# K and V split into fp16 halves once, and DMAs filling the block-diagonal operands of seven batches, in a cross-attention and ternary FFN kernel

### Which function is being tuned?

```python
def _L0_xattn_ref(x, context, Wq, Wk, Wv, Wo, bo):
    q = (x @ Wq).reshape(B, S, HEADS, DIM_HEAD).transpose(0, 2, 1, 3)
    k = (context @ Wk).reshape(B, L, HEADS, DIM_HEAD).transpose(0, 2, 1, 3)
    v = (context @ Wv).reshape(B, L, HEADS, DIM_HEAD).transpose(0, 2, 1, 3)
    attn = jnp.einsum('bhsd,bhld->bhsl', q, k) * scale
    attn = jax.nn.softmax(attn, axis=-1)
    out = jnp.einsum('bhsl,bhld->bhsd', attn, v)
    out = out.transpose(0, 2, 1, 3).reshape(B, S, INNER)
    return out @ Wo + bo
...
def _bitlinear(x, w):   # rows to int8 steps by their maximum, weights to -1, 0, 1 by their mean
    return jnp.einsum('bsi,oi->bso', _act_quant(x), _weight_quant(w))
gate = jax.nn.silu(_bitlinear(x, w_gate))      # w_gate, w_up 2048x512, w_down 512x2048
up = _bitlinear(x, w_up)
return _bitlinear(gate * up, w_down)
...
x = x + _L0_xattn_ref(_layernorm(x, axis=-1), ctx_768, ...)
x = x + _L0_ffn_ref(_layernorm(x, axis=-1), ...)
```

### What does the change do?

`kT` and `vT` are scaled and split once, in the opening, into fp16 halves that take the place of the fp32 values in the same memory (`c_wide` and `c_lo` on GpSimd, `c_hi` on ScalarE, 128x512 at a time, through the buffer `wide`). `block_diag` on VectorE stays for batch 0. For batches 1 to 7, `load_bd` copies the halves into the diagonal blocks of `kbd` and `vbd` with two DMAs each, issued by SyncE, and `round_X` waits for these. The two operands are laid out with the halves inside. The `OPENING` lists of all five engines are written anew and reach further, to about tile 13; the first lines of two of them are shown.

```diff
...
-        kbd = sb("kbd", [P, 2, 4, P], F16)
-        vbd = sb("vbd", [P, 2, 4, P], F16)
+        kbd = sb("kbd", [P, 4, 2, P], F16)
+        vbd = sb("vbd", [P, 4, 2, P], F16)
+
+        split = [w[:, :, :].rearrange("p q n -> p (q n)").bitcast(F16).rearrange("p (q y n) -> p q y n", q=4, y=2)
+                 for w in (kT, vT)]
+        wide = MV[:, 7680:8192]
...
+        g_cw = sem("g_cw")
+        a_ch = sem("a_ch")
+        g_cl = sem("g_cl")
+        d_kb = sem("d_kb")
+        d_vb = sem("d_vb")
...
+        C_T = [60, 80]
...
         OPENING = {
             "sync": (
+                "load_ctx, load_wq, load_wk, load_bo, load_x 0, load_gate 2, load_gate 1, load_x 1, load_gate 0, "
+                "load_wv, load_x 7, load_wo, load_up 0, load_x 3, load_up 1, load_up 2, load_x 2, load_x 8, "
+                "load_gate 3, load_up 3, load_x 5, load_x 4, load_x 6, turn_x 0, turn_x 1, load_down 0, load_down "
+                "1, load_down 2, turn_p 0, load_down 3, turn_x 2, turn_p 1, turn_x 3, load_bd 1 0, turn_w 1 2, "
+                "turn_w 1 3, turn_x 4, turn_p 2, turn_x 5, turn_w 2 0, turn_q 0, turn_p 3, load_bd 2 0, turn_w 2 1, "
+                "turn_x 6, load_bd 1 1, turn_q 1, turn_p 4, turn_w 2 2, turn_x 7, turn_p 5, load_x 10, load_x 9, "
...
             "gpsimd": (
+                "constants, all_max_w 0, rstd 0 0, rstd 1 0, add_bo 0, all_max 0, all_max_w 1, c_wide 0 0, x_lo 0, "
+                "o_wide 0, o_wide 1, o_wide 2, o_wide 3, x_lo 1, o_lo 0, o_lo 1, all_max 1, rstd 2 0, add_bo 1, "
+                "o_lo 2, rstd 3 0, rstd 4 0, rstd 5 0, rstd 6 0, o_lo 3, c_lo 0 0, p_norm 0, c_wide 0 1, p_lo 0, "
+                "rstd 7 0, c_lo 0 1, c_wide 0 2, add_bo 2, rstd 8 0, x_lo 2, p_norm 1, c_lo 0 2, p_lo 1, rstd 0 1, "
+                "c_wide 0 3, add_bo 3, x_lo 3, c_lo 0 3, c_wide 1 0, add_bo 4, x_lo 4, c_lo 1 0, p_norm 2, c_wide 1 "
...
+            def load_bd(b, m):
+                dst, done = ((kbd, d_kb), (vbd, d_vb))[m]
+                eng.wait_ge(g_cl, 4 * m + 4)
+                eng.wait_ge(p_X, 8 * (b - 1) + 4 * m + 4)
+                for z in (0, 64):
+                    eng.dma_start(dst[z:z + 64, :, :, z:z + 64].rearrange("p q y l -> p (q y) l"),
+                                  split[m][z:z + 64, :, :, b * LC:(b + 1) * LC].rearrange("p q y l -> p (q y) l")
+                                  ).then_inc(done, 16)
...
+            for b in range(1, NB):
+                put(jit_at(b, 0) - (8 if b > 1 else 30), load_bd, b, 0)
+                put(jit_at(b, 3) + (6 if b > 1 else -29), load_bd, b, 1)
...
+            def c_wide(m, q):
+                n = 4 * m + q
+                eng.wait_ge(v_sk, m + 1)
+                eng.wait_ge(g_cl, n)
+                eng.tensor_scalar(wide, (kT, vT)[m][:, q, :], kf[:, m:m + 1], None, ALU.mult).then_inc(g_cw, 1)
+
+            def c_lo(m, q):
+                n = 4 * m + q
+                eng.wait_ge(a_ch, n + 1)
+                eng.tensor_tensor(split[m][:, q, 1, :], wide, split[m][:, q, 0, :], ALU.subtract).then_inc(g_cl, 1)
...
+            for m in range(2):
+                for q in range(4):
+                    put(C_T[m] + 3 * q, c_wide, m, q)
+                    put(C_T[m] + 3 * q + 1.5, c_lo, m, q)
...
+            def c_hi(m, q):
+                n = 4 * m + q
+                eng.wait_ge(g_cw, n + 1)
+                eng.wait_ge((v_kb, v_vb)[m], 4)
+                eng.activation(split[m][:, q, 0, :], wide, ACT.Copy).then_inc(a_ch, 1)
...
+            for m in range(2):
+                for q in range(4):
+                    put(C_T[m] + 3 * q + 1, c_hi, m, q)
...
-            def block_diag(b, m):
+            def block_diag(m):
                 dst, src, done = ((kbd, kT, v_kb), (vbd, vT, v_vb))[m]
                 eng.wait_ge(v_sk, m + 1)
-                if b == 0:
-                    setup_done(eng, (6, 14)[m])
-                    eng.wait_ge(g_c, 4)
-                else:
-                    eng.wait_ge(p_X, 8 * (b - 1) + 4 * m + 4)
+                setup_done(eng, (6, 14)[m])
+                eng.wait_ge(g_c, 4)
                 for z in (0, 64):
-                    eng.tensor_scalar(dst[z:z + 64, 0, :, z:z + 64], src[z:z + 64, :, b * LC:(b + 1) * LC],
+                    eng.tensor_scalar(dst[z:z + 64, :, 0, z:z + 64], src[z:z + 64, :, 0:LC],
                                       kf[z:z + 64, m:m + 1], None, ALU.mult).then_inc(done, 1)
                 for n, z in enumerate((0, 64)):
-                    eng.wait_ge(done, 4 * b + n + 1)
-                    eng.scalar_tensor_tensor(out=dst[z:z + 64, 1, :, z:z + 64],
-                                             in0=src[z:z + 64, :, b * LC:(b + 1) * LC],
-                                             scalar=kf[z:z + 64, m:m + 1], in1=dst[z:z + 64, 0, :, z:z + 64],
+                    eng.wait_ge(done, n + 1)
+                    eng.scalar_tensor_tensor(out=dst[z:z + 64, :, 1, z:z + 64], in0=src[z:z + 64, :, 0:LC],
+                                             scalar=kf[z:z + 64, m:m + 1], in1=dst[z:z + 64, :, 0, z:z + 64],
                                              op0=ALU.mult, op1=ALU.subtract).then_inc(done, 1)
...
-                put(MAX_T[m] + 1.3, block_diag, 0, m)
+                put(MAX_T[m] + 1.3, block_diag, m)
...
-                put(jit_at(b, 0) - .18 * STEP, block_diag, b, 0)
-                put(jit_at(b, 3) + (.82 * STEP if b > 1 else .05), block_diag, b, 1)
...
             def round_X(b, r):
                 n = 8 * b + r
                 bank = bank_of(n)
-                if r < 4:
-                    eng.wait_ge(v_kb, 4 * b + 4)
+                if b == 0:
+                    eng.wait_ge(v_kb if r < 4 else v_vb, 4)
                 else:
-                    eng.wait_ge(v_vb, 4 * b + 4)
+                    eng.wait_ge(d_kb if r < 4 else d_vb, 32 * b)
...
-                            mm = eng.matmul(bank[:, q * P:(q + 1) * P], wqT[:, x, q, r * P:(r + 1) * P], kbd[:, y, q, :],
+                            mm = eng.matmul(bank[:, q * P:(q + 1) * P], wqT[:, x, q, r * P:(r + 1) * P], kbd[:, q, y, :],
...
-                        mm = eng.matmul(bank[:, :], vbd[:, x, r - 4, :], wo[:, y, r - 4, :],
+                        mm = eng.matmul(bank[:, :], vbd[:, r - 4, x, :], wo[:, y, r - 4, :],
...
```

More of the change, by code:

```diff
@@ L332, in xattn_ffn @@
             "sync": (
-                "load_ctx, load_wk, load_wq, load_gate 0, load_gate 1, load_x 0, load_gate 2, load_x 1, load_wv, "
-                "load_x 2, load_wo, turn_x 0, load_gate 3, load_up 0, load_up 1, turn_x 1, load_up 2, load_x 3, "
-                "load_up 3, load_bo, load_x 4, load_x 5, turn_x 2, load_down 0, load_x 6, load_x 7, load_down 1, "
[4 rows of a table removed]
-            "gpsimd": (
[6 rows of a table removed]
-            "scalar": (
[13 rows of a table removed]
-            "vector": (
[18 rows of a table removed]
+                "load_ctx, load_wq, load_wk, load_bo, load_x 0, load_gate 2, load_gate 1, load_x 1, load_gate 0, "
+                "load_wv, load_x 7, load_wo, load_up 0, load_x 3, load_up 1, load_up 2, load_x 2, load_x 8, "
+                "load_gate 3, load_up 3, load_x 5, load_x 4, load_x 6, turn_x 0, turn_x 1, load_down 0, load_down "
[8 rows of a table added]
+            "gpsimd": (
[11 rows of a table added]
+            "scalar": (
[18 rows of a table added]
+            "vector": (
[26 rows of a table added]
             "tensor": (
                 "setup 0, setup 1, setup 2, setup 3, setup 4, setup 5, setup 6, setup 7, setup 8, setup 9, setup "
[9 rows of a table removed]
[13 rows of a table added]
         }
```

### What does the profiler show before the change?

The page is one execution under the profiler, slowest core; times in us unless marked ns, Lnnn a source line. Parts: engine busy times, 40 slices in busy tenths (PEclk is TensorE's granted clock), DMA queues, the critical chain, the costliest instruction groups (busy, mean ns, idle before and its releaser), DMA issues.

```text
span 1203.5 us, 17256 instructions
## 1 busy us (share of the span) xinstructions
PE 1102.5 (92%) x5204; PEld 509.8 (42%) x5266; DVE 1091.2 (91%) x2463; ACT 701.0 (58%) x883; POOL 429.4 (36%) x534
## 2 busy tenths in 40 slices
PE   5636889999999999999999999999999999999998
PEld 3323434444444444444444444444444444444433
DVE  4449999999999999999999999999999999999996
ACT  2336676656665665666656665656556665565544
POOL 1037623434343343334333433333333344334100
PEclk9768999999999999999999999999999999999999
DMA  7724585454453454544544555345545455444343
GB/s 279 218 71 114 120 157 101 101 93 99 108 112 85 103 105 110 97 88 105 109 96 93 103 110 106 89 94 110 107 88 104 101 114 105 97 106 81 79 92 92
DMA packets 343484, 130.65 MB, mean 109 GB/s; under 512 B 319968, under 2 KB 320480, under 8 KB 342880
## 3 DMA queue, kind: packets, MB, share of 16 engines
q1 hardware_dynamic: 343392, 129.55, 48.8%
HBM read 34.08 MB, written 16.78 MB: 42 GB/s over the span
## 4 chain that ended last, share of the span: by engine, by line
DVE 48%; PE 27%; issue 15%; DMA 4%; ACT 3%; POOL 1%; DVEq 0%; SPq 0%; ACTq 0%; POOLq 0%
PE ps L1142 13%; DVE FF L882 7%; DVE hm L886 7%; PE ps L1158 5%; DVE bns L868 4%; DVE FF L939 3%; PE ps L1082 3%; PE ps L1083 3%; PE ps L1085 3%; DVE am L940 2%; DVE den L927 2%; DMA FF<-FF 2%; DVE xr L959 2%; DVE xr L874 2%; ACT FF L666 2%
## 5 line engine op out<-in xcount | busy, mean ns | idle before, releaser
L1142 PE MATMUL ps<-wgT,FF 128*128 128x512 bf16 x1024 | 267.7, 384 | 32.3 <-DMA FF<-FF 32.1
L1142 PE MATMUL ps<-wW,FF 128*128 128x512 bf16 x1024 | 267.8, 385 | 0.0
L675 ACT ACTIVATE FF<-FF,c 128x1024 int16<-128x1024 f32 x128 | 140.0, 1141 | 178.6 <-DVE c L896 178.6
L1158 PE MATMUL ps<-wW,FF 128*128 128x512 bf16 x962 | 218.4, 379 | 5.9 <-DMA FF<-FF 2.6
L666 ACT ACTIVATE FF<-ps,sg 128x512 f32<-128x512 f32 x256 | 172.3, 675 | 20.0 <-PE ps L1142 19.2
L886 DVE TENSOR_REDUCE hm<-FF 128x1 f32<-128x512 f32 x256 | 174.2, 680 | 4.6
L882 DVE TENSOR_TENSOR FF<-FF,ps 128x512 f32<-128x512 f32 x256 | 172.3, 673 | 3.1 <-PE ps L1142 2.3
L1142 PEld LDWEIGHTS ps<-wgT,FF 128*128 128x128 bf16 x1024 | 96.5, 98 | 157.9 <-DMA FF<-FF 50.9
L544 POOL TENSOR_SCALAR ve<-mv 128x1 f32<-128x1 f32 x128 | 47.7, 373 | 306.2 <-DVE mv L869 275.5
L1142 PEld LDWEIGHTS ps<-wW,FF 128*128 128x128 bf16 x1024 | 101.2, 99 | 124.9 <-issue 6.6
L1158 PEld LDWEIGHTS ps<-wW,FF 128*128 128x128 bf16 x1024 | 99.9, 98 | 124.3 <-issue 4.5
(11 more groups left out here) (120 smaller groups left out, 1647.3 us busy)
## 6 DMA issues: line engine op xcount, KB each, us to landing
xr<-in_x SPq DMA_DIRECT2D x64, 256.0 KB, 2.8
out<-xr SPq DMA_DIRECT2D x64, 256.0 KB, 2.0
FF<-in_L_ffn_w_gate SPq DMA_DIRECT2D x4, 1024.0 KB, 11.7
wW<-in_L_ffn_w_up SPq DMA_DIRECT2D x4, 1024.0 KB, 8.9
FF<-in_L_ffn_w_down SPq DMA_DIRECT2D x4, 1024.0 KB, 5.3
FF<-FF SPq DMA_TRANSPOSE x192, 3.2
MV<-in_L_xattn_Wq SPq DMA_DIRECT2D x1, 1024.0 KB, 8.2
MV<-in_L_xattn_Wo SPq DMA_DIRECT2D x1, 1024.0 KB, 11.8
```

What stands on the lines that cost most here:

```text
L675: eng.activation(q16h[:, 1024 * z:1024 * z + 1024], h[:, t % 2, 1024 * z:1024 * z + 1024], ACT.Copy, scale=c2[:, t:t + 1]).then_inc(a_qh, 1)
L1142: mm = eng.matmul(bank[n % 2][:, :].rearrange("p (o f) -> p o f", o=4), qxT[:, i % 2, k, :], w[:, 4 * f:4 * f + 4, k, :], start=(k == 0), ...
L1158: mm = eng.matmul(y_bank(i)[:, :], hT[:, i % 2, c, :], wdT[:, c, :], start=(c == 0), stop=(c == 15))
```

### What were the times without the change?

| | |
|---|---|
| time, median of 3 runs | 1204.06 us (1202.31 to 1204.07) |
| the profiled execution | span 1203.5 us |
| TensorE (PE) busy | 1102.5 us, 92% |
| VectorE (DVE) busy | 1091.2 us, 91% |
| ScalarE (ACT) busy | 701.0 us, 58% |
| GpSimd (POOL) busy | 429.4 us, 36% |
| chain that ended last | DVE 48%, PE 27%, issue 15%, DMA 4% |
| DMA, q1 | 343392 packets, 129.55 MB, 48.8% of 16 engines' span |
| transposes FF<-FF | 192, median 3.2 us from issue to landing |

### What was predicted before the run?

VectorE was taken to fall behind in the steady part, with TensorE close after it. 1204 us less 13 (steady part), less 3 (opening), plus 2 (copies and GpSimd passes) gave 1190 us, range 1178 to 1201 us.

### Did it help?

The kernel now needs 3.7% less time.

The kernel after takes 1157.85 us (1157.54 to 1158.45) against 1203.71 us before, a ratio of 0.9629 with a 95% interval of 0.9615 to 0.9643: 46 us faster. The forecast was 1190 us. The profiled execution has a span of 1155.8 us; its chain that ended last is 53% VectorE and 20% TensorE.

The account below looks back on a forecast made before the run.

Parts of the forecast that it names:

- VectorE falls behind, TensorE stands close after it: Steady part, 300 to 600 us: VectorE busy 288.1, TensorE 289.7 of 300 us; TensorE waits for transposes issued behind VectorE's casts.
- Of 24 us taken from VectorE in the steady part a little over half, 13 us, comes back: Steady part, 150 to 1150 us: some 24 of 28 us removed lie there; gain capped by TensorE's idle time, taken as 13 us.
- The opening gives 3 us, from the writes of batch 1: Opening: VectorE full from about 105 us, TensorE has room; removing batch 1's 4 us of writes gives 3 us with the new order.
- The copies and the GpSimd passes cost 2 us: 14 pairs of copies plus 19 us of GpSimd passes: 2 us charged in all, for delaying a transpose or a tile's start.
- the strongest way to the other side: Opening: GpSimd's 19 us start first tiles 10 us later; copies eat half the steady gain: 1209 us; chance of slower 0.09.

### Why was the prediction wrong: twice the expected gain in the steady part, and the lists?

The kernel went from 1203.71 to 1157.85 us, 46 us; the forecast was 14 us, with a range that ended at 1178 us. The main cause is the writes taken from VectorE: with the new lists in place, leaving out those of batches 3 to 7 alone gave 29.1 us, as TensorE no longer waits for transposes that come late behind them. The second is the rewritten lists, 15.6 us by themselves.

- **VectorE falls behind, TensorE stands close after it.** Right. In the kernel before TensorE waited 26.8 us between 300 and 1150 us for transposes issued behind VectorE's casts; in the kernel after, 4.8 us. There it is busy for 299.94 us between 300 and 600 us, and a batch of eight tiles takes 130.4 us, where TensorE is the limit.

- **Of 24 us taken from VectorE in the steady part a little over half, 13 us, comes back.** This is the step that failed most in size, and the main cause of the result. With the new lists and VectorE writing all operands the kernel took 1188.33 us, without the writes of batches 3 to 7 1159.22 us: 29.1 us for writes that last 20.1 us (32.2 us for eight batches, times 5/8). More comes back than was removed. With K's writes alone gone it took 1172.66 us, about half way, so each pair of writes (the passes for one operand of one batch) counts by itself.

  The chain that ended last in the kernel before shows how one pair acts, from 448 to 475 us (start, duration):

```profile
450.03 0.69 DVE kbd L822
...
450.75 0.36 DVE kbd L822
451.14 0.49 DVE kbd L826
451.65 0.48 DVE kbd L826
...
466.45 0.86 DVE FF L954
467.33 3.14 DMA FF<-FF
...
470.52 3.38 PE ps L1142 x8
```

  The writes take 2.1 us on a chain that runs through VectorE nearly without a break up to the cast at 466.45 us; its transpose lands at 470.5 us. TensorE's timeline of the same kernel, with the usual pace ahead of it:

```profile
463.16 1.03 PE L1142 MATMUL ps<-wW,FF 128*128 128x512 bf16 x4
464.24 3.40 PE L1158 MATMUL ps<-wW,FF 128*128 128x512 bf16 x15
470.52 1.89 PE L1142 MATMUL ps<-wgT,FF 128*128 128x512 bf16 x4 [2.87 <-DMA FF<-FF]
472.20 1.70 PE L1142 MATMUL ps<-wW,FF 128*128 128x512 bf16 x4
```

  It waits 2.87 us, and the next four matmuls take 1.89 us instead of 1.03. This is the longest such wait of the kernel before; the ten from 300 to 950 us last 2.0 to 2.9 us, and after five of them the next four matmuls still take 1.04 us. What all the writes cost is read from the two kernels that differ in nothing else, over tiles 8 to 48, first with VectorE writing everything, then without the writes of batches 3 to 7:

```profile
300.90:981.20 680.30, 657.70 (x3172) 300.19 (x3171) 648.22 (x1478) 415.81 (x521) 258.35 (x320) 0.99 0.48 101
```

```profile
300.90:954.20 653.30, 651.48 (x3182) 298.35 (x3181) 629.67 (x1441) 414.89 (x520) 258.70 (x320) 1.00 0.49 105
```

  Of the 27.0 us between them, 20.8 are idle time of TensorE (22.6 less 1.8), as much as the writes last, and 6.2 are slower work (657.70 less 651.48). The slower work goes with the clock: after the wait of 2.87 us the granted clock fell from the upper of its two levels, 2.4 GHz, towards the lower, 1.2 GHz, and from 474 us on it was full again. The stretch just after the wait, in the kernel before:

```profile
470.50:474.00 3.50, 3.48 (x10) 1.32 (x11) 3.20 (x10) 2.76 (x3) 1.39 (x4) 0.56 0.58 147
```

  The kernel after has 1.00 from 300 to 600 us. The Trainium skill, "TensorE: Matmul & The Clock Gate", Part 1, says that the throttled state is the default and activity releases it; by that rule the trace agrees. The forecast had only the idle time in it, 10.3 us in 300, and called a part of that unrelated to these writes; without them TensorE was idle for 0.4 us in the same 300, so nearly all of it was owed to them.

- **The opening gives 3 us, from the writes of batch 1.** The direction was right, the source was not. The new lists alone, with every write still on VectorE, took 1188.33 us against 1203.95 us, 15.6 us. I had treated the rewriting as neutral. Two parts were found in it. First, in the old list SyncE stood before the transposes of x tiles 0 and 1 until 28.8 and 49.0 us, with loads of `w_gate` and `w_up` behind them; moving these loads ahead, in the old lists, gave 7.5 us (1196.44 us). Second, the new lists reach to tile 13: cut to the old length the kernel took 1195.13 us, 7 to 8 us more than with the full lists, and tiles 0 to 8 took 135.2 us instead of 124.7. The two add up to about the 15.6 us, but what the order of the loads is worth within the new lists was not measured. TensorE's longest waits in the opening are not where the gain lies. They stand in the kernel before, and again with the loads ahead:

```profile
PE ps L1125 <- DVE MV L809: 16.1, 1, 16.1
PE ps L1076 <- POOL wo L581: 14.6, 1, 14.6
```

```profile
PE ps L1124 <- DVE MV L808: 16.6, 1, 16.6
PE ps L1075 <- POOL wo L580: 13.6, 1, 13.6
```

  With the new lists cut short the longest are 6.3 and 6.2 us, and yet tile 0 comes at 169.2 us against 169.3 with the loads ahead.

- **The copies and the GpSimd passes cost 2 us.** Not refuted, and measured only in part. Steady batches take 130.4 us with the copies and 130.4 to 131.0 us without copies and writes, so the copies cost nothing that can be seen there; they land in 2.1 us and are issued 13 us ahead of their first reader (at 420.2 us for a matmul at 433.5 us). With the new lists, no split, no copies, and VectorE writing batches 1 and 2, the kernel took 1159.22 us, 1.4 us more than the kernel after. This is a difference of the gain from those writes and the cost of the split, which took 22.4 us of GpSimd instead of the 19 us in the forecast, and it doesn't show the cost alone. At the places that the new lists give it, the split does not delay the start: tile 0 comes at 171.0 us with it and at 170.6 us with the new lists and VectorE writing all. Put into the old lists at the places I chose, it made tile 0 14 us later, and the whole kernel took 1192.09 us, although its batches ran at 130.5 us. So the strongest way to the other side, GpSimd's work delaying the first tiles by 10 us, exists, but the lists of this change avoid it.

The sum, by medians: 15.6 us from the lists, 29.1 us from the writes of batches 3 to 7, and 1.4 us for the rest (writes of batches 1 and 2 gone, split and copies added), together 46.1 us. By the traces the middle term is 26.5 us. Which of the new lists' places inside the reach beyond tile 8 count was not taken apart.

### What carries over to other kernels?

Where two engines are both nearly full, look at what a piece of work that comes once in a while delays: if each occurrence is followed by a wait of the limiting engine, removing it can return its whole duration, as here (20.8 us of idle time for 20.1 us of writes), and on top of it the slower work after the waits (6.2 us here). The limiting engine's idle time is then the estimate to start from, and not a share of the work removed. A diff that rewrites the order of an opening is a change of its own; read which instruction each in-order queue stands at, and what waits behind it, before calling it neutral. Moving work to an idle engine cost nothing visible at one set of places in the lists, and 14 us at another, where ScalarE stood behind it in order.

### What had not been expected of the hardware

- A wait of 2.87 us of TensorE was followed by a granted clock of 0.56 in the mean from 470.5 to 474 us (kernel before), and four matmuls of 512 columns took 1.89 instead of 1.03 us. The length of the wait alone does not decide it: with the new lists and VectorE writing all, a wait of 1.96 us was followed by 1.75 us for four such matmuls, one of 3.05 us by 1.04 us:

```profile
316.20 1.75 PE L1163 MATMUL ps<-wgT,FF 128*128 128x512 bf16 x4 [1.96 <-DMA FF<-FF]
```

```profile
658.79 1.04 PE L1163 MATMUL ps<-wgT,FF 128*128 128x512 bf16 x4 [3.05 <-DMA FF<-FF]
```

- Copies of 64 KB between places in SBUF, in 128-byte pieces, landed in 2.1 to 2.2 us; the kernel's stores of 256 KB, four times as much, land in 2.0 us.
- On GpSimd, the scaling of a 128x512 fp32 tile by a per-partition scalar took 1.62 to 1.69 us, longer than the subtraction of two tiles into fp16, 1.16 us.
